# Ordering the matmuls of an attention iteration by their kind, fp32 and fp32r

### What is the reference?

```python
q = hidden @ Wq.T                                   # 16 heads x (128 + 64 rope)
ckv = hidden @ Wkva.T                               # 64 latent + 64 rope
kv = rms_norm(ckv[..., :64], w) @ Wkvb.T            # 16 heads x (128 key + 128 value)
q_pe, k_pe = rope(q_pe), rope(k_pe)
scores = einsum('bhqd,bhkd->bhqk', q_full, k_full) * SCALE
attn = softmax(where(causal, scores, min))
out = einsum('bhqk,bhkd->bhqd', attn, v) @ Wo.T
x = layernorm(x + out)
x = layernorm(x + (silu(x @ w_gate.T) * (x @ w_up.T)) @ w_down.T)
```

### What does the change do?

On TensorE both diagonal scores (fp32) come first, directly behind the transposes, then the fp32r scores, the queries, the projections and the values, and then both weight products in fp32. The residual of the third iteration from the end moves ahead of the scores. On ScalarE and VectorE the copy and the sum of the value result (`o_low_half`, `o_add`) of pair s move from iteration s+1 to the later part of iteration s, and the last gate and up split moves behind the last split of the attention output. In the last three iterations the exponentials stand together, and `b_high`, `b_low` come behind the value result.

```diff
                 if s >= 1:
                     pe.wait_ge(max_ready[h], s)
                 nc.tensor.matmul(s_ps[h][:, 0:P], q0[:, i, h, :], kt[:, :], start=True, stop=True)
+            for h in range(2):
                 last = three(s_ps[h][:, P:CAUSAL], q1_hi[:, i, h, :], q1_lo[:, i, h, :], kt_hi[:, :], kt_lo[:, :],
                              True, True)
                 last.then_inc(s_done[h], 1)
...
                 transposes(s)
                 if s == 0:
                     fold_b(1)
-                if s + 2 < NP:
-                    scores(s + 2)
-                if s + 3 < NP:
-                    queries(s + 3)
-                if s + 4 < NP:
-                    fold_a(s + 4)
-                if s in B_PAIR:
-                    fold_b(B_PAIR[s])
                 if s == NP - 3:
                     pe.wait_ge(q_lo_ready, NP)
                     pe.wait_ge(x_loaded, 16)
                     for t in range(NT):
                         residual(out_ps, x_res, t)
+                if s + 2 < NP:
+                    scores(s + 2)
+                if s + 3 < NP:
+                    queries(s + 3)
                 if s in PROJECTED:
                     project(PROJECTED[s])
                 values(s)
+                if s + 4 < NP:
+                    fold_a(s + 4)
+                if s in B_PAIR:
+                    fold_b(B_PAIR[s])
             project(range(3, NP))
...
             for s in range(NP):                      # ScalarE
                 for h in range(2):
                     pt_high(s, h)
-                if s >= 1:
-                    o_low_half(s - 1)
-                else:
+                if s == 0:
                     b_high(1)
                 if s < NP - 3:
                     gate_up_high(s)
                     for h in range(2):
                         exps(s + 2, h)
                     q_parts(s + 3)
+                    o_low_half(s)
                     if s + 4 < NP:
                         fold_hi(s + 4)
                     if s in B_PAIR:
                         b_high(B_PAIR[s])
                 else:
                     if s + 2 < NP:
-                        exps(s + 2, 0)
+                        for h in range(2):
+                            exps(s + 2, h)
+                    o_low_half(s)
                     b_high(s)
-                    if s + 2 < NP:
-                        exps(s + 2, 1)
-                    gate_up_high(s)
-            o_low_half(NP - 1)
+                    if s < NP - 1:
+                        gate_up_high(s)
             act.wait_ge(o_sum_ready, NP)
             copy(o_hi[:, NP - 1, :], o_sum[:, (NP - 1) % 2, :]).then_inc(last_o_hi_ready, 1)
+            gate_up_high(NP - 1)
...
             for s in range(NP):                      # VectorE
                 pt_low(s, 0)
+                if s + 2 < NP:
+                    maxima(s + 2, 0)
+                pt_low(s, 1)
+                if s + 2 < NP:
+                    maxima(s + 2, 1)
+                if s == 0:
+                    b_low(1)
                 if s < NP - 3:
-                    maxima(s + 2, 0)
-                    pt_low(s, 1)
-                    maxima(s + 2, 1)
-                    if s >= 1:
-                        o_add(s - 1)
-                    else:
-                        b_low(1)
                     gate_up_low(s)
                     for h in range(2):
                         row_reciprocals(s + 2, h)
                     q_low(s + 3)
+                    o_add(s)
                     if s + 4 < NP:
                         fold_lo(s + 4)
                     if s in B_PAIR:
                         b_low(B_PAIR[s])
                 else:
                     if s + 2 < NP:
-                        maxima(s + 2, 0)
-                        o_add(s - 1)
-                        pt_low(s, 1)
-                        maxima(s + 2, 1)
-                        b_low(s)
                         for h in range(2):
                             row_reciprocals(s + 2, h)
-                    else:
-                        pt_low(s, 1)
-                        o_add(s - 1)
-                        b_low(s)
-                    gate_up_low(s)
-            o_add(NP - 1)
+                    o_add(s)
+                    b_low(s)
+                    if s < NP - 1:
+                        gate_up_low(s)
             dve.wait_ge(last_o_hi_ready, 1)
             low(o_lo[:, NP - 1, :], o_sum[:, (NP - 1) % 2, :], o_hi[:, NP - 1, :]).then_inc(last_o_lo_ready, 1)
+            gate_up_low(NP - 1)
```

### What does the profiler show before the change?

How to read it: one execution, slowest core, us unless ns; L and a number is a source line. 1 busy time by engine, 2 the same in 40 slices (tenths; PEclk the granted TensorE clock), 3 DMA queues, 4 the chain that set the end, 5 groups by cost and what they waited for, 6 DMA issues and landing times.

```text
span 93.9 us, 1830 instructions; the slowest of 8 cores (87.8 to 93.9 us)
## 1 busy us (share of the span) xinstructions
PE 84.3 (90%) x601; PEld 76.2 (81%) x601; DVE 58.7 (62%) x199; ACT 51.0 (54%) x156; POOL 46.1 (49%) x89
## 2 busy tenths in 40 slices
PE   4967991999999999999999999999989999999920
PEld 5856980699979899997999777779976999999910
DVE  1220424111677879897889897899475389884360
ACT  5002333112979979997999987968103254561000
POOL 6104077000388590989958497663259993000220
PEclk9999588556999999999999999999999999999999
DMA  0797289998916991002300187160000000000003
GB/s 0 99 228 236 49 270 280 353 305 297 396 51 201 253 326 36 7 0 21 119 0 0 19 317 248 23 209 0 0 7 0 0 0 3 0 0 7 0 0 112
DMA packets 4249, 10.50 MB, mean 112 GB/s; under 512 B 656, under 2 KB 1296, under 8 KB 4240
## 3 DMA queue, kind: packets, MB, share of 16 engines
q1 hardware_dynamic: 4240, 10.39, 36.2%
HBM read 10.13 MB, written 0.26 MB: 111 GB/s over the span
## 4 chain that ended last, share of the span: by engine, by line
PE 67%; DMA 13%; DVE 6%; SPq 4%; ACT 4%; issue 3%; POOL 1%; POOLq 1%
DMA wb_raw<-wb_dram 13%; PE o_ps L322 6%; PE a_ps L269 6%; PE b_ps L332 5%; PE t_ps L305 5%; PE s_ps L294 4%; PE q_ps L255 3%; PE q_ps L254 3%; PE q_ps L253 3%; ACT prob L473 3%; PE s_ps L440 2%; PE t_ps L440 2%; PE s_ps L445 2%; PE t_ps L445 2%; PE o_ps L253 2%
## 5 line engine op out<-in xcount | busy, mean ns | idle before, releaser
L765 POOL TENSOR_SCALAR prob<-prob,rrow 128x128 f32<-128x128 f32 (+1 forms) x32 | 13.6, 444 | 11.0 <-DVE rrow L594 11.0
L473 ACT ACTIVATE prob<-prob,nmax 128x128 f32<-128x128 f32 (+1 forms) x32 | 14.2, 445 | 2.1 <-DVE nmax L587 2.1
L587 DVE CUSTOM_DVE_ANT_0 prob<-s_ps,mask 128x128 f32<-128x128 f32 (+1 forms) x32 | 10.0, 351 | 2.7 <-PE s_ps L255 2.7
L269 PEld LDWEIGHTS a_ps<-wa_raw 128*128 128x128 f32 x64 | 8.6, 209 | 2.1 <-DMA wa_raw<-wa_dram 1.3
L269 PE MATMUL a_ps<-wa_raw 128*128 128x64 f32 x64 | 9.1, 289 | 1.1 <-DMA wa_raw<-wa_dram 1.1
L570 DVE TENSOR_TENSOR pt_lo<-t_ps,pt_hi 128x384 fp32r<-128x384 f32 x16 | 8.7, 555 | 1.9 <-ACT pt_hi L458 1.3
L778 POOL TENSOR_TENSOR rstd<-vareps,mhalf 128x1 f32<-128x1 f32 x4 | 2.2, 551 | 14.7 <-DVE vareps L628 14.7
L744 POOL TENSOR_SCALAR o_hi<-o_sum 128x256 fp32r<-128x256 f32 x7 | 4.8, 688 | 8.6 <-DVE o_sum L606 8.6
L253 PE MATMUL q_ps<-xt_hi,a_hi 128*128 128x256 f32 x28 | 8.4, 300 | 0.0
L254 PE MATMUL q_ps<-xt_lo,a_hi 128*128 128x256 f32 x28 | 8.3, 295 | 0.0
L458 ACT ACTIVATE pt_hi<-t_ps 128x384 fp32r<-128x384 f32 x16 | 7.0, 486 | 2.3 <-PE t_ps L305 1.9
(11 more groups left out here) (153 smaller groups left out, 261.7 us busy)
## 6 DMA issues: line engine op xcount, KB each, us to landing
wa_raw<-wa_dram SPq DMA_DIRECT2D x8, 448.0 KB, 8.7
ff_raw<-wff_dram SPq DMA_DIRECT2D x6, 512.0 KB, 6.0
wb_raw<-wb_dram SPq DMA_DIRECT2D x8, 320.0 KB, 6.7
xt<-xt_dram SPq DMA_DIRECT2D x1, 256.0 KB, 6.3
x_res<-x_dram SPq DMA_DIRECT2D x1, 256.0 KB, 3.4
out_dram<-y SPq DMA_DIRECT2D x2, 128.0 KB, 1.7
wkva_raw<-wkva_dram SPq DMA_DIRECT2D x1, 128.0 KB, 3.3
normw<-norm_w_dram SPq DMA_DIRECT2D x1, 32.0 KB, 10.1
```

The costliest lines, as they stand in the source:

```text
L269: last = nc.tensor.matmul(a_ps[:, at:at + LORA], wa_raw[:, s % A_SLOTS, h * HID + c * P:h * HID + (c + 1) * P], wa_raw[:, s % A_SLOTS, WA_ ...
L473: last = nc.scalar.activation(prob[:, i, h, cols], prob[:, i, h, cols], ACT.Exp, bias=nmax[:, i, h, t:t + 1], scale=-1.0, accum_out=rowsum ...
L587: last = nc.vector.tensor_tensor_reduce(out=prob[:, i, h, cols], in0=s_ps[h][:, cols], in1=mask[:, (1 - t) * P:2 * P], scale=-SCALE, scala ...
L765: last = nc.gpsimd.tensor_scalar(prob[:, i, h, cols], prob[:, i, h, cols], rrow[:, i, h, t:t + 1], 1.0, ALU.mult, ALU.mult)
```

### How fast was the old version?

| | |
|---|---|
| time, median of 3 runs | 95.27 us (94.98 to 95.34) |
| the profiled execution | 95.73 us, span of its slowest core 93.9 us |
| spans of its cores | 87.8 to 93.9 us |
| core 2, used below | span 87.8 us, granted TensorE clock 1.000 |
| busy, slowest core | TensorE 84.3 us (90%), VectorE 58.7, ScalarE 51.0, GpSimd 46.1 |

### What did the forecast say?

TensorE was barely the limit at 4.87 us an iteration; afterwards a 5.4 us ring of ScalarE and VectorE work would bound steady iterations. Loss 1.9 + 2.1 - 0.3 = 3.7 us on 95.27 gave 99.0 us, range 96.2 to 101.5.

### What happened to the run time?

Slower: a run takes 5.9% more time than it did.

| | before | after |
|---|---|---|
| time, median | 95.27 us | 100.95 us (100.25 to 101.77) |
| ratio, 95% interval | | 1.0588 (1.0461 to 1.0714) |
| spans of the cores, profiled execution | 87.8 to 93.9 us | 93.4 to 99.4 us |
| a core at clock 1.000 | core 2: 87.8 us | core 6: 93.4 us |

The change makes the kernel 5.7 us slower. The cores begin the work on the pairs at different times, 20.9 to 26.9 us into their spans before and 20.7 to 26.7 after. It took 41.24 us before (core 2) and takes 46.92 after (core 6): 5.68 us, the whole loss. The other cores agree: 41.22 to 41.24 us before, 46.79 to 46.92 after.

The account below looks back on a forecast made before the run.

Parts of the forecast that it names:

- The gain by fewer kind changes: TensorE's matmul order: two fewer fp32/fp32r changes in six iterations, about 0.09 us each, about 1.1 us, mostly hidden behind waits.
- the other side: Whole kernel: waits find uncounted slack, TensorE stays the limit, 1.1 us come off in full, 94.2 us; faster given 0.13.
- The 0.3 us of it near the end: Near the end: the part of TensorE's gain not hidden behind waits, perhaps 0.3 us off the time.
- The ring of the loop: pt_low to next pt_low without TensorE: 5.4 us against 4.87; hidden in iterations with both weight products; loss 1.9 us.
- 0.4 longer: First iteration: the ring's loss there was put at 0.4 us, part of the 1.9 us.
- The tail, the term that was too small: Last three iterations: sum, b_low and gate and up subtraction between values and next pt_low, 0.7 us each, 2.1 us.

### Why was the prediction right, and which terms were wrong in size?

The prediction was: 99.0 us against 95.27, because the new order of ScalarE and VectorE closes a ring, a closed series of work and waits from one pt_low to the next, that is longer than TensorE's work. It came to 100.95 us, 1.0588 times the time before (1.0461 to 1.0714). The direction and the mechanism held; two terms were wrong in size.

**The main cause.** With the matmuls ordered by kind, TensorE needs the value result summed early. So its copy (`o_low`, ScalarE, 0.60 us) and sum (`o_add`, VectorE, 0.85 us) moved from places where they filled waits to the end of the iteration, in series with the exponentials ahead of them and the next pt_low behind them. In the last three iterations the splits of the output weights and of the gate and up weights joined that series. Of the 5.68 us that the attention lost at full clock, the first five iterations hold 1.49 and the last three with the projections 4.19. With only the last three put back to their old order, 3.64 us came back (97.65 us in all). With those two splits alone moved behind the next pt_low, 1.92 us came back. With the copy and the sum cut to 32 of 256 columns, 1.82 us came back, 1.10 of them in the first five iterations. The order of the matmuls is not the cause by itself: with TensorE's whole list put back and only the other two engines changed, the kernel took 103.57 us, and with TensorE's last three iterations alone put back only 0.39 us came back at full clock. Nor is it harmless by itself: TensorE's new list with the other two engines as before took 104.96 us.

**The gain by fewer kind changes.** The step was: an fp32r matmul behind an fp32 one costs about 0.09 us more, two fewer changes in six iterations, 1.1 us, hidden by the waits. The size is not supported. The 0.09 was read from one distance, from the start of the first fp32r matmul to the next start. But from the first diagonal score to the first query, where one of the two changes was saved, TensorE took 1.15 us before and 1.17 after. What TensorE gains is seen in the iterations that it filled: 0.24 us in the first of the changed kernel, and 0.02 and 0.19 in the fourth and fifth with the copy and the sum cut short. That is far from an even 0.18 us in each, so the 94.2 us of the other side could not have been reached by this gain. The 0.3 us of it near the end was seen in no run.

**The ring of the loop.** The step put it at 5.4 us and the loss at 1.9. The chain after the change shows turns of 5.55 and 5.54 us where TensorE's iteration had been 4.87, and the loss of the first five iterations is 1.49. That this is near 1.9 is in part luck. The first iteration was 0.24 us shorter, not 0.4 longer. The third, which has both weight products, should have hidden the ring and lost 0.68: its turn took 5.88 us (pt_low at 34.34 and 40.22 us), as one more subtraction of weights, 0.33 us, stands in it, and TensorE's 5.66 did not cover that.

**The tail, the term that was too small.** The step gave the last three iterations 0.7 us each, 2.1, less a gain of 0.3; the 0.7 was an estimate that was not added up from rows. They lost 1.17, 1.32 and 1.70, together 4.19. The series from one values to the next was named rightly, save for its first member, the copy. It is 4.55 us in the chain: values 0.99, copy 0.62, sums 0.88, the two subtractions 0.94, pt_low and the start of the next values 1.12. Before, the same turn took 2.95. TensorE's last weight product, 0.58 us, was missed too: it stands behind the last values, ahead of the projections.

**What the share of busy time would have said.** Before, TensorE was busy all of a 4.87 us iteration, so it was the engine to relieve. The Trainium skill, Perfetto Trace Analysis, section Identifying the Most-Contended Engine, says to find the engine with the highest occupancy and to optimise it first, and warns that for TensorE matmul busy time is a poor measure. In this case's trace that points to TensorE, and so to this change; but what had to move for it set the time: TensorE gained at most 0.24 us an iteration and the kernel lost 5.7. The same page of the Trainium skill, section Optimization Strategy, asks which semaphore blocks an engine in its gaps. The trace agrees, as the waits for pt_low ahead of the values (1.5 and 1.3 us) led to the chain.

**What stays open.** That the loop loses by the ring is shown for its fourth and fifth iterations by the shortened sum; the first three were not undone one by one, and the third also waits 0.3 us for a part of GpSimd's. Of the tail's 4.19 us the two splits account for 1.9; how the rest divides between the copy, the sum and the last weight product is read from the chain and was not tried alone. An order by kind on TensorE with no such ring was not tried.

### What carries over to other kernels?

When an order on one engine is changed, write down the closed ring of the others: from an instruction over everything that must come in series back to the same instruction of the next iteration, adding the work that merely stands between them on an in-order engine. If that ring is longer than the busy engine's iteration, it sets the time, and work that had filled a wait is the first to look at. Do this for the last iterations as well as for the steady ones: here TensorE had 3.75 us of work in the seventh against 4.87 in a steady one, and the last three lost 4.19 of 5.68 us.

### What did the runs show of the hardware?

One wait of the same length had two outcomes. With only TensorE's last three iterations put back to their old order, TensorE stood still 1.93 to 1.94 us ahead of a weight product on all eight cores. On five of them (cores 1, 2, 3, 4 and 7) the granted clock then went from 1.00 to 0.50, that is from 2.4 to 1.2 GHz, for some 3 us (64 to 67 us in the trace of core 3, the slowest), while on cores 0, 5 and 6 it stayed at 1.00 through that stretch. The iteration with this wait took 6.85 to 7.12 us on the five and 5.56 to 5.57 on the three; over the last three iterations and the projections core 3 took 19.83 us and core 6 18.27, a price of 1.56 us. The Trainium skill, TensorE: Matmul & The Clock Gate, section What's actually happening, says that a gate sets the array's clock by how busy the array has recently been. That agrees in kind, and does not tell the five cores from the three. With the change itself the waits were 1.3 and 1.5 us and no core paid: the attention took 46.79 to 46.92 us on all eight, and on the slowest, whose clock stayed at 1.00 there, the last three iterations and the projections took 18.69 us, against 18.66 on core 6.
